# Queries and keys of the second attention by way of a scratch tensor in HBM, in DMAs of eight head pairs

## What was changed

The projections keep high and low parts of queries and keys alike (`high`, `low`: 128 partitions x 4 x 512), store each whole to a scratch tensor in HBM (1 MB a DMA), and load the keys from there with six DMAs per chunk: half the heads, one part, 16 partitions x 8 pairs x 512. Queries come with six such DMAs per chunk, for four units at a time, into two tiles instead of four tiles of one unit each; GpSimd no longer splits them. The shift goes in four DMAs per unit instead of eight, with the maxima kept in an order to suit. `attention_plan` now assumes that units 0 to 7 have their queries early and that a later chunk's come when the scores of the chunk before the last have ended.

```diff
-    query_ready = {n: 8.0 + 2.5 * n for n in range(QUERY_TILES)}
+    query_ready = {n: 6.0 if n < NG else 9.0 for n in range(2 * NG)}
...
-                if kt == key_tiles(j) - 1 and n + QUERY_TILES < units:
-                    query_ready[n + QUERY_TILES] = end + 5.0
+                if kt == key_tiles(j) - 1 and n % NG == NG - 1 and n + NG + 1 < units:
+                    query_ready.update({m: end + 8.0 for m in range(n + NG + 1, n + 2 * NG + 1)})
...
-        q_t = sb("q_t", [P, 2, TOKENS])
+        scratch = nc.dram_tensor("att_scratch", (2, 2 * DIM, TOKENS), F32).ap()
...
+KEY_PARTS = {0: 0, 1: 1, 2: 0}
+QUERY_PARTS = {0: 0, 1: 0, 2: 1}
+
+
+def place_parts(sp, to, scratch, base, half, part, kept, to_columns, columns):
+
+    of = scratch[kept, base:base + DIM, columns].rearrange("(r a c) t -> a c r t", a=2, c=D1)[half]
+    return sp.dma_start(to[head_rows(half, D1 * part, D1), :, to_columns].bitcast(F32), of)
...
-                    sp.wait_ge(s["k_high_done"], 2 * c + 2)
-                    sp.wait_ge(s["k_low_done"], 2 * c + 2)
-                    for h in range(H1):
-                        half, rows = h // 8, slice(D1 * (h % 8), D1 * (h % 8) + D1)
-                        for part, of in enumerate((k_hi, k_lo, k_hi)):
-                            sp.dma_start(key[head_rows(h, D1 * part, D1), h // 2, cols].bitcast(F32), of[rows, half, :].bitcast(F32)).then_inc(s["keys_placed"], 16)
+                    for sem, of, part, kept in (("high_done", high, 0, "high_kept"), ("low_done", low, 1, "low_kept")):
+                        sp.wait_ge(s[sem], 4 * (c + 1))
+                        sp.dma_start(scratch[part, :, cols].rearrange("(f p) t -> p f t", p=P), of[:].bitcast(F32)).then_inc(s[kept], 16)
+                    sp.wait_ge(s["high_kept"], 16 * (c + 1))
+                    sp.wait_ge(s["low_kept"], 16 * (c + 1))
+                    for half in range(2):
+                        for part in KEY_PARTS:
+                            place_parts(sp, key, scratch, DIM, half, part, KEY_PARTS[part], cols, cols).then_inc(s["keys_placed"], 16)
...
-                        for half in range(2):
-                            if c >= 1:
-                                act.wait_ge(s["keys_placed"], 16 * 3 * H1 * c)
-                            nc.scalar.activation(k_hi[:, half, :], bank[2 + half][:], ACT.Copy).then_inc(s["k_high_done"], 1)
-                        for half in range(2):
-                            nc.scalar.activation(q_t[:, half, c * CH:(c + 1) * CH], bank[half][:], ACT.Copy).then_inc(s["q_taken"], 1)
+                        if c >= 1:
+                            act.wait_ge(s["high_kept"], 16 * c)
+                        for f in range(4):
+                            nc.scalar.activation(high[:, f, :], bank[f][:], ACT.Copy).then_inc(s["high_done"], 1)
...
-        query = sb("query", [P, QUERY_TILES, 2, CH], F32R)
-        q_hi, q_lo = sb("q_hi", [P, 2, CH], F32R), sb("q_lo", [P, 2, CH], F32R)
+        query = [sb(f"query{i}", [P, H1 // 2, CH], F32R) for i in range(2)]
...
-                split(0)
-                split(1)
-                split(2)
...
-                for n in range(QUERY_TILES):
-                    place_queries(n)
+                def place_queries(m):
+                    c = UNITS[NG * m][0]
+                    if m >= 2:
+                        sp.wait_ge(s["scores_done"], GROUP * (last_step[NG * (m - 1) - 1] + 1))
+                    for half in range(2):
+                        for part in QUERY_PARTS:
+                            place_parts(sp, query[m % 2], scratch, 0, half, part, QUERY_PARTS[part], slice(0, CH), slice(c * CH, (c + 1) * CH))\
+                              .then_inc(queries_placed[m % 2], 16)
+
+                place_queries(0)
+                place_queries(1)
...
-                        if n >= 1 and n - 1 + QUERY_TILES < len(UNITS):
-                            place_queries(n - 1 + QUERY_TILES)
+                        if n % NG == 0 and 1 <= n // NG < NCH - 1:
+                            place_queries(n // NG + 1)
```

More of the change, by code:

```diff
@@ L1270 @@
 UNITS = [(c, g) for c in (0, 3, 2, 1) for g in range(NG)]
-QUERY_TILES = 4
 PROB_STEPS = 4
@@ L1424, in attention_stage @@
 def attention_stage(core):
+    nc = core.nc
     with ExitStack() as ctx:
@@ L1437, in attention_stage @@
         attended = sb("attended", [P, NT, DIM])
-        attention_projections(core, q_t, key, v_one, w_o_t, attended)
-        attention_heads(core, q_t, key, v_one, attended)
+        attention_projections(core, scratch, key, v_one, w_o_t, attended)
+        attention_heads(core, scratch, key, v_one, attended)
         attention_output(core, attended, w_o_t)
@@ L1446, in head_rows, with attention_projections @@
     return slice(start, start + count)
-def attention_projections(core, q_t, key, v_one, w_o_t, xn):
+KEY_PARTS = {0: 0, 1: 1, 2: 0}
[3 more added lines that the diff above has]
+    return sp.dma_start(to[head_rows(half, D1 * part, D1), :, to_columns].bitcast(F32), of)
+def attention_projections(core, scratch, key, v_one, w_o_t, xn):
     nc, inp = core.nc, core.inp
@@ L1504, in _ @@
                     if t % TPC == 2 and c >= 0:
-                        for half in range(2):
[L1506 to L1509, removed]
+                        if c >= 1:
+                            dve.wait_ge(s["low_kept"], 16 * c)
+                        for f in range(4):
+                            dve.wait_ge(s["high_done"], 4 * c + f + 1)
+                            nc.vector.tensor_tensor(low[:, f, :], bank[f][:], high[:, f, :].bitcast(F32), ALU.subtract).then_inc(s["low_done"], 1)
+                dve.wait_ge(s["low_done"], 4 * NCH)
             @block.gpsimd
@@ L1538, in _ @@
                         act.wait_ge(s["turned_back"], TPC * (c + 1))
-                        for half in range(2):
-                            if c >= 1:
-                                act.wait_ge(s["keys_placed"], 16 * 3 * H1 * c)
-                            nc.scalar.activation(k_hi[:, half, :], bank[2 + half][:], ACT.Copy).then_inc(s["k_high_done"], 1)
-                        for half in range(2):
-                            nc.scalar.activation(q_t[:, half, c * CH:(c + 1) * CH], bank[half][:], ACT.Copy).then_inc(s["q_taken"], 1)
+                        if c >= 1:
+                            act.wait_ge(s["high_kept"], 16 * c)
+                        for f in range(4):
+                            nc.scalar.activation(high[:, f, :], bank[f][:], ACT.Copy).then_inc(s["high_done"], 1)
                 act.wait_ge(s["v_copied"], NT)
-                act.wait_ge(s["q_taken"], 2 * NCH)
+                act.wait_ge(s["high_done"], 4 * NCH)
             @block.tensor
@@ L1580, in _ @@
                             if c >= 1:
-                                pe.wait_ge(s["q_taken"], 2 * c)
-                                pe.wait_ge(s["k_low_done"], 2 * c)
+                                pe.wait_ge(s["low_done"], 4 * c)
                         for f in range(4):
@@ L1586, in attention_projections, with attention_heads @@
     core.end_step()
-def attention_heads(core, q_t, key, v_one, attended):
+def attention_heads(core, scratch, key, v_one, attended):
     nc = core.nc
@@ L1609, in sb @@
             return core.sb(f"atth_{name}", shape, dt, ctx)
-        query = sb("query", [P, QUERY_TILES, 2, CH], F32R)
-        q_hi, q_lo = sb("q_hi", [P, 2, CH], F32R), sb("q_lo", [P, 2, CH], F32R)
-        maxima = sb("maxima", [P, 2, GROUP, TPC, NCH + 1])
-        row_max = sb("row_max", [P, 2, GROUP, TPC])
-        shift = sb("shift", [P, 2, GROUP, 2, TPC])
+        query = [sb(f"query{i}", [P, H1 // 2, CH], F32R) for i in range(2)]
+        maxima = sb("maxima", [P, 2, 2, 2, TPC, NCH + 1])
+        row_max = sb("row_max", [P, 2, 2, 2 * TPC])
+        shift = sb("shift", [P, 2, 2, 2, 2 * TPC])
         shift_t = sb("shift_t", [2 * GROUP * TPC, 2, P], F32R)
@@ L1623, in attention_heads @@
         names = ("maxima_cleared filled slot_taken row_max_done shift_high_done shift_ready scores_done exp_done masked"
-                 " values_done drained q_high_done q_low_done").split()
+                 " values_done drained").split()
         s = {n: core.sem(f"atth_{n}") for n in names}
@@ L1627, in attention_heads @@
         shift_placed = [core.sem(f"atth_shift_placed{i}") for i in range(2)]
-        per_unit, per_shift = 16 * 3 * GROUP, 16 * 2 * GROUP
+        per_chunk, per_shift = 16 * 6, 16 * 4
         def key_rows(h, count, first, width):
@@ L1633, in query_rows @@
         def query_rows(n, h, count, first, width):
-            return query[head_rows(h, 0, count), n % QUERY_TILES, h // 2, first:first + width]
+            g = UNITS[n][1]
+            return query[n // NG % 2][head_rows(h, 0, count), (GROUP * g + h) // 2, first:first + width]
         def by_head(tensor, c, g):
@@ L1662, in _ @@
                       .then_inc(s["masked"], 1)
```

(38 more changed lines are left out.)

6 lines of the change are left out of this document (3 added, 3 removed).

## The computation

```python
def proj(W):
    return (x @ W.T).reshape(B, S, H, D).transpose(0, 2, 1, 3)
q = _rope(proj(Wq))
k = _rope(proj(Wk))
v = proj(Wv)
scores = jnp.einsum('bhsd,bhtd->bhst', q, k) * attn_scale
causal = jnp.triu(jnp.ones((S, S), dtype=bool), k=1)
scores = jnp.where(causal, -jnp.inf, scores)
probs = jax.nn.softmax(scores, axis=-1)
out = jnp.einsum('bhst,bhtd->bhsd', probs, v)
out = out.transpose(0, 2, 1, 3).reshape(B, S, E)
return out @ Wo.T
```

## Where the time went without the edit

| what | value |
| --- | --- |
| median of 3 runs (lowest, highest) | 2329.78 us (2329.5, 2344.99) |
| the profiled execution's own time | 2334.38 us |
| its span | 2332.6 us |
| TensorE / VectorE / ScalarE / GpSimd busy | 83% / 69% / 39% / 43% |
| mean granted TensorE clock | 0.891 |
| first cast of keys, first matmul of the heads block | 1624.3 us, 1770.33 us |
| last scores matmul starts | 2272.4 us |

### Profiler output for the unedited kernel

One profiled execution on the slowest core, in us unless ns is written; L12 is line 12 of the kernel. 1 busy time (PEld: TensorE's weight loads), 2 busy tenths in 40 slices (PEclk: granted clock), 3 DMA queues, 4 the chain that ended last, 5 costly groups with the idle time before them and its releaser, 6 DMA issues. The chain is left out here.

```text
span 2332.6 us, 33316 instructions
## 1 busy us (share of the span) xinstructions
PE 1940.5 (83%) x10072; PEld 1106.1 (47%) x10072; DVE 1613.1 (69%) x2774; ACT 909.5 (39%) x1866; POOL 1005.9 (43%) x908
## 2 busy tenths in 40 slices
PE   4748998999999999999999999567314889999996
PEld 3634555555555555555555554455202433444435
DVE  6667878777778778687787785775103687778735
ACT  1223443443444433434434334111001346677771
POOL 0023685795775857956857766012101201001110
PEclk8868999999999999999999999678655678799998
DMA  2100000000000000000000000111221000000001
GB/s 84 65 8 5 8 1 5 9 1 5 8 1 12 1 5 8 1 5 8 1 5 0 1 1 1 39 39 32 49 46 37 22 8 12 12 8 15 15 2 37
DMA packets 33624, 36.14 MB, mean 15 GB/s; under 512 B 10816, under 2 KB 25664, under 8 KB 33344
## 3 DMA queue, kind: packets, MB, share of 16 engines
q1 hardware_dynamic: 32272, 33.14, 5.3%
q10 hardware_dynamic: 1200, 1.31, 0.2%
HBM read 19.21 MB, written 2.10 MB: 9 GB/s over the span
## 5 line engine op out<-in xcount | busy, mean ns | idle before, releaser
L1177 POOL TENSOR_TENSOR lath_summed<-lath_summed,lath_probs 128x512 f32<-128x512 f32 (+3 forms) x528 | 584.3, 1128 | 119.0 <-ACT lath_probs L1100 108.9
L1100 ACT ACTIVATE lath_probs<-lath_shifted 128x512 f32<-128x512 f32 (+3 forms) x640 | 357.6, 565 | 682.8 <-DVE lath_shifted L1211 641.9
L1211 DVE TENSOR_TENSOR lath_shifted<-lath_score,lath_shift 128x512 f32<-128x512 f32 (+3 forms) x640 | 385.2, 607 | 145.5 <-PE lath_score L986 130.1
L1218 DVE TENSOR_REDUCE lath_maxima<-lath_max 128x1 f32<-128x512 f32 (+3 forms) x640 | 380.2, 605 | 130.0 <-PE lath_max L1007 82.9
L1822 ACT ACTIVATE atth_probs<-atth_score 128x512 f32<-128x512 f32 (+3 forms) x640 | 293.7, 540 | 204.6 <-PE atth_score L1742 202.4
L1783 DVE TENSOR_REDUCE atth_maxima<-atth_slot 128x2 f32<-128x1024 f32 (+3 forms) x288 | 287.2, 1043 | 87.9 <-PE atth_slot L1725 86.9
L994 PE MATMUL lath_out<-lath_probs,lat_latent 128*64 128x512 f32 (+3 forms) x1280 | 306.5, 558 | 0.0
L1007 PE MATMUL lath_max<-lat_key_hi,lath_query_hi 128*128 128x512 f32 (+3 forms) x640 | 265.4, 423 | 17.9 <-DVE lath_maxima L1218 16.6
L982 PE MATMUL lath_score<-lath_query_hi,lat_key_hi 128*128 128x512 f32 (+3 forms) x640 | 266.3, 416 | 3.7 <-DVE lath_shifted L1211 3.7
L986 PE MATMUL lath_score<-lath_query_hi,lat_key_lo 128*128 128x512 f32 (+3 forms) x640 | 256.2, 400 | 0.0
L983 PE MATMUL lath_score<-lath_query_lo,lat_key_hi 128*128 128x512 f32 (+3 forms) x640 | 237.4, 371 | 0.0
(11 more groups left out here) (332 smaller groups left out, 2579.3 us busy)
## 6 DMA issues: line engine op xcount, KB each, us to landing
att_key<-attp_k_hi SPq DMA_DIRECT2D x128, 32.0 KB, 2.0
atth_query<-atth_q_hi SPq DMA_DIRECT2D x128, 32.0 KB, 2.0
ffn_a_w<-in_L_ffn_W SPq DMA_DIRECT2D x2, 1024.0 KB, 11.3
lat_raw_out<-in_L_attn_w_out SPq DMA_DIRECT2D x8, 256.0 KB, 2.6
lat_rope<-in_c_rope_feature SPq DMA_DIRECT2D x1, 2048.0 KB, 9.9
ffn_b_w<-in_L_ffn_W SPq DMA_DIRECT2D x2, 1024.0 KB, 7.1
mix_a_factors<-in_L_ffn_factors SPq DMA_DIRECT2D x8, 256.0 KB, 4.4
att_key<-attp_k_lo SPq DMA_DIRECT2D x64, 32.0 KB, 2.0
```

The source lines that it names most:

```text
L1100: nc.scalar.activation(probs[:, prob_slot(j, kt), h, q0:CH], shifted[:, 2 * (kt % 2) + h, q0:CH], ACT.Exp, scale=SCALE0).then_inc(s["exp_d ...
L1177: last = nc.gpsimd.tensor_tensor(summed[:, j % 2, h, q0:CH], so_far, probs[:, prob_slot(j, kt), h, q0:CH], ALU.add)
L1211: nc.vector.tensor_tensor(shifted[:, 2 * (kt % 2) + h, q0:CH], score_bank[score_place(j, kt, h) % 3][:, q0:CH], shift[:, j % 2, h, q0:CH], ...
L1218: nc.vector.reduce_max(maxima[:, h, i, kc:kc + 1], max_bank[(i * (nj + 1) + kc) % 2][:, 0:width], AX.X).then_inc(s["maxima_taken"], 1)
```

## A guess before measuring

It took the issue of small DMAs on one queue as the limit, not TensorE or bandwidth. Keys 74, less 2 for queries, plus 10 for the first shift and 5 more: 87 off 2329.8, near 2243 us, range 2212 to 2275.

## Measured

Faster: a run takes 3.0% less time than it did.

| | before | after |
| --- | --- | --- |
| median, lowest, highest | 2331.45 us (2329.5, 2344.99), 4 runs | 2265.38 us (2253.45, 2270.36), 4 runs |
| after / before | | 0.9697, 95% interval 0.9642 to 0.9752 |
| span of the profiled execution | 2332.6 us | 2266.8 us |
| second attention: start to first matmul of the heads block | 187.9 us | 143.7 us |
| first matmul of the heads block to the last division in it | 505.6 us | 476.7 us |

The change is faster by 66 us, 3%. Its two parts in the trace: 44.2 us come from the stretch up to the first matmul of the heads block, 29.0 us from that block. The sum is 73.2 us; the profiled execution after had 6.9 us more before the second attention begins (its first statistics start at 1589.41 us, against 1582.47 us), in code that the change doesn't touch, and 0.4 us more behind it.

The account below looks back on a forecast made before the run.

Parts of the forecast that it names:

- The last cast moves 61 us earlier: ScalarE's last cast of the second attention's key chunks: from 1726 to about 1665, chunks taking about 15 us.
- From the last cast: 3 us for casts and subtractions, 9 for the last stores, 9 for six loads of 1.5 MB, and 10 for the first queries with their start: Second attention, last cast to first queries: keys complete at 1686 instead of 1760, about 74 us earlier; queries about 10 us.
- The small DMAs as a sign of the full rate: Key DMAs: 53 GB/s with engines 24% busy taken to mean a full rate of 220 GB/s for these packets.
- The first shift leaves 10 us sooner: Heads block: first shift, before at 1792.60 behind 48 query DMAs, leaves some 10 us sooner with 12 ahead.
- Half the shift DMAs, the freer order and the splits gone from GpSimd: some 5 us: Heads block, a stage that TensorE fills otherwise: these together give perhaps 5 us more.
- The case that the prediction made against itself: Loads writing 16 partitions no faster than 53 GB/s: a chunk 38 us instead of 34, end near 2366 us; slower 0.03.

## Afterwards

### Why the prediction was right on the whole, and where it was off

The prediction was 2243 us, range 2212 to 2275, faster; measured were 2265.38 us, 66 us less than before. The main cause of the gain is the one it named: the second attention's keys went to their places by 192 small DMAs, issued one behind the other on a single queue at about 0.63 us each, and ScalarE's casts, the copies that make the high parts of the next chunk, waited for them. With the keys alone sent through HBM the kernel took 0.973 of the time before; the whole change took 0.970. With the same small DMAs left as they were but issued from two queues it took 0.975: nothing has to go through HBM for this gain. Under the title "DMA: Bandwidth & Descriptors", section "Issuing engines are not separate DMA queues", the Trainium skill says that starting DMAs from several engines only saves the time that the sequencer takes to initiate them, "which is usually small relative to the DMA itself". This kernel agrees with the first half; here that time was the limit, 30 us for a chunk's 48 DMAs with the DMA engines 24% busy.

- **The last cast moves 61 us earlier.** Measured from the start of the second attention it moved 54.2 us (143.7 to 89.5). The casts came 17.5, 17.6 and 12.7 us apart where 15 was forecast, and the last waited 4.22 us for a store. Nearly right.
- **From the last cast: 3 us for casts and subtractions, 9 for the last stores, 9 for six loads of 1.5 MB, and 10 for the first queries with their start.** This is the step that failed, and the term that was mis-sized. It took 220 GB/s as the full rate, from a window in which the DMA engines were 24% busy at 53 GB/s. The loads ran at 118 GB/s with the engines full; the stores themselves ran at 365 GB/s but first had to wait for the loads ahead of them in the queue. From the last cast to the last store's issue were 5.7 us, from there to the keys' loads 16.8 us, from there to the query loads 16.2 us, and from those to the first matmul 15.6 us. So the stage from the second attention's start to the first matmul of its heads block gained 44.2 us instead of 72. The destination of 16 partitions is the likely reason for the rate: with the loads cut over 48 partitions, with the same bytes and packets but with other rows than the right ones, they ran at 169 GB/s, the stage was another 16.5 us shorter, and the kernel took 0.9605 of the time before.
- **The small DMAs as a sign of the full rate.** The same step, seen from its premise, that 53 GB/s at a share of 0.24 means 220 GB/s at full share. Issued from two queues, the small key DMAs gave 103 GB/s at a share of 0.48, still in that proportion; the loads into 16 partitions gave 118 GB/s at a share of 1.07, about half of it.
- **The first shift leaves 10 us sooner.** From the first matmul of the heads block to the issue of the first shift (the row maxima, sent as two more rows of the query tile) were 22.3 us before and 14.0 us after: 8.2 us. Nearly right.
- **Half the shift DMAs, the freer order and the splits gone from GpSimd: some 5 us.** Far too small. The heads block became 29.0 us shorter in the profiles. TensorE's idle time in it fell by 15.9 us: six waits for the shift are gone, the first of 7.3 us, which is the earlier first shift of the step above, and five later ones of 1.5 to 2.5 us, 9.2 us together. The same 2896 matmuls were busy 13.1 us less, at a mean granted clock of 0.88 instead of 0.84: in the kernel before, the clock was at half for 8 to 20 us behind such waits. The prediction named neither these waits nor the clock. The clock doesn't hang on the waits alone: the changed kernel ran 26 us at 0.54 in mid-block (1921 to 1947 us), busy throughout and with no wait for the shift ahead of it.

  With only the shift DMAs halved in the kernel before, the block fell from 505.6 to 472.3 us and the kernel took 0.988 of its time (interval 0.981 to 0.996): that alone was enough for a block as short as the changed one. The other direction, eight shift DMAs in the changed kernel, brought four waits and a block of 492.7 us in the trace but no measurable difference in the timed runs (0.9693 of the time before, where the change took 0.9697), so whether the changed kernel needs the halved DMAs stays open. One more part of the 29.0 us is chance: the unchanged block took 494.6, 505.6 and 518.6 us in three profiles, at mean clocks of 0.87, 0.84 and 0.81, the changed one 467.0, 468.8 and 476.7 us, the last with the stretch of 26 us that the other two lack.
- **The errors cancelled in part.** The stage came out 28 us worse than forecast, the block 14 us better. The total was off by 22 us, 7 of them from code ahead of the second attention that the change doesn't touch; that it was off by less than the stage is luck.
- **The case that the prediction made against itself** was that loads into 16 partitions run no faster than 53 GB/s. The fear was of loads slower than it had counted, and these came, but at 118 GB/s it cost only part of the gain.

What the change gives back can be read from the run with the keys alone: there the stage took 125.6 us, 18.1 us less than with the whole change. By the code, sending the queries through HBM doubles the stores, and makes the first unit wait for six loads instead of twelve small copies. Keys alone with four shift DMAs was not tried.

### What to carry to other kernels

Divide the time of a stretch by the number of DMAs on its queue: where that comes out at a fixed 0.6 us and the DMA engines are a quarter busy, as here, try fewer DMAs or a second queue: here they took off 2.7% and 2.5%. Before replacing many small DMAs by a few large ones, count the partitions that each one writes, and take its rate from a transfer of the same width with full engines. And where TensorE is the limit, expect a wait of 2 us to cost more than its own length if the clock falls behind it, and look in several profiles, as the clock also falls without one.

### What the runs showed of the hardware that was not expected

- Loads from HBM in 2 KB packets into 16 partitions: 118 GB/s at a DMA share of 1.07; into 48 partitions (of fewer different rows): 169 GB/s at 1.02; stores from 128 partitions: 365 GB/s at 0.94.
- A wait of TensorE of 1.47 us was enough to be followed by a granted clock of 0.50 for 8 us, and in another case of 0.52 on average for 20.5 us, with TensorE busy all the time. In the profiles of all kernels of this case, 16 waits for the shift, of 1.4 to 2.6 us, met TensorE at full clock; behind 15 of them the clock was 0.50 to 0.55 over the stretch from 1.5 to 5.5 us after their end, behind one (1.80 us long) it stayed at 1.00.
- The clock also fell with no such wait ahead: in the changed kernel it was 1.00 from 1910 to 1921 us with TensorE busy 10.8 of 11 us, then 0.54 for 26 us with TensorE busy throughout.
- DMAs issued by ScalarE between its own instructions cost about as much as on SyncE: four copies of values with 24 key DMAs among them, and the casts, made a chunk 21 us, and both queues together moved 103 GB/s at a share of 0.48.
